# Where the late product, the down projection and the K' units stand within a period

## What was changed

In TensorE's loop the late product and the down projection stand directly behind the row transposes, ahead of K' unit 8. The first gate and up stand behind units 8 and 9 and are followed by the first transposes of the probabilities; units 10 to 12 follow, then the second gate and up with the second transposes, then 13 to 15. ScalarE's loop takes its copies in the same new order. VectorE, GpSimd and the DMA queue are as before.

```diff
 # TensorE
                 fill(n, 7)
                 if live(n, 1):
                     transpose_xq(n - 1)
-                fill(n, 8)
                 if live(n):
                     late(n)
                 if live(n, 2):
                     down(n - 2)
+                fill(n, 8)
+                fill(n, 9)
                 if live(n, 1):
                     gate_up(n - 1, 0)
-                fill(n, 9)
+                if live(n):
+                    prob_transposes(n, 0)
                 fill(n, 10)
-                if live(n):
-                    prob_transposes(n, 0)
                 fill(n, 11)
+                fill(n, 12)
                 if live(n, 1):
                     gate_up(n - 1, 1)
                 if live(n):
                     prob_transposes(n, 1)
-                fill(n, 12)
                 fill(n, 13)
 # ScalarE
                 if live(n, 1):
                     take_xq(n - 1)
                 take(n, 8)
+                take(n, 9)
                 if live(n, 1):
                     tanh(n - 1, 0)
-                take(n, 9)
+                if live(n):
+                    take_probs(n, 0)
                 take(n, 10)
-                if live(n):
-                    take_probs(n, 0)
                 take(n, 11)
+                take(n, 12)
                 if live(n, 1):
                     tanh(n - 1, 1)
                 if live(n):
                     take_probs(n, 1)
-                take(n, 12)
                 take(n, 13)
```

More of the change, by code:

```diff
@@ L557, in _ @@
                     down(n - 2)
+                fill(n, 8)
+                fill(n, 9)
                 if live(n, 1):
                     gate_up(n - 1, 0)
-                fill(n, 9)
-                fill(n, 10)
                 if live(n):
                     prob_transposes(n, 0)
+                fill(n, 10)
                 fill(n, 11)
+                fill(n, 12)
                 if live(n, 1):
@@ L694, in _ @@
                 take(n, 8)
+                take(n, 9)
                 if live(n, 1):
                     tanh(n - 1, 0)
-                take(n, 9)
-                take(n, 10)
                 if live(n):
                     take_probs(n, 0)
+                take(n, 10)
                 take(n, 11)
+                take(n, 12)
                 if live(n, 1):
```

## The computation

```python
# attention: 16 heads of 64, causal and key mask
q, k, v = norm(x) @ Wq, ctx @ Wk, ctx @ Wv
dots = where(causal | mask, -max, q_h @ k_h.T / 8)
x = x + concat_h(softmax(dots) @ v_h) @ Wo + bo
# feed-forward: hidden 512, ternary weights, rows rounded to 8 bits
n = norm(x)
x = x + bit(silu(bit(n, w_gate)) * bit(n, w_up), w_down)
```

## Where the time went without the edit

| | |
|---|---|
| time, median of 3 runs | 748.62 us (747.3 to 749.07) |
| profiled execution, time / span | 748.02 / 746.2 us |
| TensorE matmuls busy | 712.4 us (95%) |
| VectorE / ScalarE / GpSimd busy | 577.6 / 508.8 / 325.6 us |
| chain that ended last | TensorE 91%, issue 3%, DMA 2% |
| granted TensorE clock, mean | 0.986 |

### Profiler output for the unedited kernel

One profiled execution on the slowest core, in us unless ns is written; L12 is line 12 of the kernel. 1 busy time (PEld: TensorE's weight loads), 2 busy tenths in 40 slices (PEclk: granted clock), 3 DMA queues, 4 the chain that ended last, 5 costly groups with the idle time before them and its releaser, 6 DMA issues.

```text
span 746.2 us, 19521 instructions
## 1 busy us (share of the span) xinstructions
PE 712.4 (95%) x7770; PEld 429.1 (58%) x7802; DVE 577.6 (77%) x1442; ACT 508.8 (68%) x899; POOL 325.6 (44%) x324
## 2 busy tenths in 40 slices
PE   5999999999999999999999999999999999999862
PEld 4765666565556655555566565556665655566431
DVE  4556787888788888878878787878878887877773
ACT  3666767867676777667776876667678676766551
POOL 1032544455445434553453445445444554444431
PEclk9999999999999999999999999999999999999995
DMA  6201012021211202020121112021120311111111
GB/s 201 77 2 30 16 23 57 16 66 22 58 24 35 53 13 61 22 65 17 38 51 22 51 24 64 18 59 27 26 54 15 66 23 29 24 32 28 23 22 28
DMA packets 71942, 29.50 MB, mean 40 GB/s; under 512 B 36264, under 2 KB 71340, under 8 KB 71852
## 3 DMA queue, kind: packets, MB, share of 16 engines
q1 hardware_dynamic: 71852, 28.25, 16.3%
HBM read 15.66 MB, written 4.19 MB: 27 GB/s over the span
## 4 chain that ended last, share of the span: by engine, by line
PE 91%; issue 3%; DMA 2%; POOL 1%; DVE 1%; SPq 1%; ACT 0%; POOLq 0%; another core or an unknown queue 0%; DVEq 0%
PE ps_up L336 14%; PE ps_up L438 8%; PE ps_kv L336 7%; PE ps_low L336 7%; PE ps_a L458 7%; PE ps_b L533 5%; PE ps_up L328 4%; PE ps_up L329 4%; PE ps_up L330 4%; PE ps_low L446 4%; PE ps_a L462 4%; PE ps_u L520 2%; PE ps_low L330 2%; PE ps_kv L329 2%; PE ps_kv L328 2%
## 5 line engine op out<-in xcount | busy, mean ns | idle before, releaser
L581 ACT ACTIVATE vp<-ps_up 128x512 f32<-128x512 f32 x128 | 74.0, 600 | 135.3 <-PE ps_up L336 135.2
L1001 POOL TENSOR_TENSOR hid_b<-hid,neg_round 128x512 bf16<-128x512 f32 x64 | 65.3, 1041 | 182.1 <-ACT hid L581 182.1
L1016 POOL TENSOR_TENSOR prob_up<-prob_up,row_rec 128x512 f32<-128x512 f32 x64 | 65.9, 1051 | 144.2 <-DVE row_rec L839 144.2
L336 PE MATMUL ps_up<-n_w,ct 128*32 128x512 f32 x1024 | 121.7, 592 | 0.0
L581 ACT ACTIVATE kp<-ps_up 128x512 f32<-128x512 f32 x130 | 77.8, 599 | 21.1 <-PE ps_up L330 11.8
L1004 POOL TENSOR_TENSOR prob_up<-prob_up,row_max 128x1024 f32<-128x1024 f32 x32 | 61.2, 1914 | 65.6 <-DVE row_max L824 65.6
L817 DVE TENSOR_TENSOR prob_up<-ps_up,bias_up 128x1024 f32<-128x1024 f32 x32 | 39.2, 1225 | 55.5 <-PE ps_up L438 55.3
L458 PEld LDWEIGHTS ps_a<-vp,prob_t 128*32 128x32 f32 x2048 | 57.2, 110 | 19.4 <-issue 19.4
L336 PE MATMUL ps_kv<-n_w,ct 128*32 128x512 f32 x512 | 66.7, 592 | 0.0
L336 PE MATMUL ps_low<-n_w,ct 128*32 128x512 f32 x512 | 66.7, 592 | 0.0
L336 PEld LDWEIGHTS ps_up<-n_w,ct 128*32 128x32 f32 x1024 | 32.7, 110 | 57.4 <-issue 57.4
(11 more groups left out here) (195 smaller groups left out, 1616.0 us busy)
## 6 DMA issues: line engine op xcount, KB each, us to landing
x_in<-in_x SPq DMA_DIRECT2D x64, 64.0 KB
ctx_in<-in_ctx SPq DMA_DIRECT2D x16, 256.0 KB, 4.7
x_res<-in_x SPq DMA_DIRECT2D x64, 64.0 KB
out<-x SPq DMA_DIRECT2D x64, 64.0 KB
hid_t<-hid_b SPq DMA_TRANSPOSE x64, 3.1
kp<-in_L_xattn_Wk SPq DMA_DIRECT2D x1, 512.0 KB, 3.6
kp<-in_L_xattn_Wq SPq DMA_DIRECT2D x1, 512.0 KB, 4.5
kp<-in_L_xattn_Wv SPq DMA_DIRECT2D x1, 512.0 KB, 5.3
```

What stands on the lines that cost most here:

```text
L336: t = mm(dst[h4 * R:(h4 + 1) * R, :], ct[par][:, col:col + R], n_w[:, h4 % 2, QB * (h4 // 2):QB * (h4 // 2) + QB, :].rearrange("p a e -> p ...
L581: copy = lambda dst, src, **kw: nc.scalar.activation(dst, src, ACT.Copy, **kw)
L1001: p.tensor_tensor(hid_b[:, c, :], hid[:, c, :], neg_round[:].broadcast_to([P, F]), ALU.add).then_inc(hb_ready, 1)
L1016: p.tensor_tensor(prob_up[:, half, :, :], prob_up[:, half, :, :], rows(row_rec[:, 0, :], H, R), ALU.mult).then_inc(normed, 1)
```

## A guess before measuring

The prediction took TensorE to bound the kernel. It added waits of 15 x 0.45 = 6.8 us and about 0.6 us of handover, counting the other terms as nothing, and forecast 756 us, range 752 to 759.5 us.

## On the chip

Change in run time: +0.71%.

The changed kernel took 752.66 us (median of 7 runs, 748.82 to 755.47) beside 747.3 us for the kernel before in the same comparison: ratio 1.0071, 95% interval 1.0046 to 1.0095. By the ratio it is slower by 5.3 us.

A forecast was written before the change was run, and what follows sets the result against it.

The forecast's parts named there:

- TensorE bounds the kernel; a new order gains only by closing a gap and costs where an operation reaches TensorE before its data.: TensorE, whole kernel: busy 712.4 of 746.2 us, almost gapless inside a period; the same matmuls are issued in both orders.
- Even periods lack the data, by 0.45 us, and odd ones have them.: First probability transposes, 0.70 us earlier: GpSimd's half has 0.25 us slack in even periods, 1.17 us in odd ones.
- The wait costs 0.45 us in each of 15 periods, and about 0.6 us in all for handover.: TensorE at the first probability transposes, 15 even periods: waiting for GpSimd costs 6.8 us, plus about 0.6 us handover.
- One resumption of the K' units is saved, and the short matmuls stand in one row; that counts as nothing, or up to 0.1 us either way.: TensorE, each period: one K' resumption fewer, as many short matmuls hiding no weight load; nothing, or 0.1 us either way.
- The later second gate is covered by the gap before the next scores.: Period's end: second gate one K' unit later moves VectorE's and ScalarE's tail 0.70 us, which the gap should cover.

## Review

### Why the prediction was right, and where its terms were off

The main cause of the slowdown is a wait of TensorE for GpSimd in even periods. The change brings the first transposes of the probabilities one K' unit (0.70 us) earlier, and there GpSimd's first normalised half is not yet ready. Even periods grew from 21.45 to 21.78 us. With one VectorE reduction of 0.41 us moved from ahead of the row sums to behind them, the changed kernel's even periods fell to 21.54 us and its time to 747.72 us; with the transposes moved alone in the old kernel, even periods grew to 21.79 us. A smaller cause, 0.085 us in odd periods, is that a K' unit (three matmuls of 512 columns) now follows the down projection directly.

*TensorE bounds the kernel; a new order gains only by closing a gap and costs where an operation reaches TensorE before its data.* The first half was right, with 713.2 of 747.8 us busy. The second was not complete: odd periods grew by 0.085 us with no engine to wait for.

*Even periods lack the data, by 0.45 us, and odd ones have them.* Right. The context split on VectorE stands ahead of the row sums in even periods only, GpSimd starts 14.13 us behind the period's first scores there and 13.21 in odd periods, and the new waits of the transposes' load for GpSimd stand in even periods alone, in 14 of the 15 that the prediction counted; the first one did not grow.

*The wait costs 0.45 us in each of 15 periods, and about 0.6 us in all for handover.* This term was mis-sized: even periods grew by 0.33 us, not by 0.49 (7.4 us over 15). The prediction took the lateness of the weight load, which it had nearly right, for the lateness of the matmul. The load ran 0.23 us ahead of its matmul (419.80 and 420.03 in the kernel before), while TensorE was still busy with the matmul in front, and part of a late load is therefore free: with K' unit 8 put back behind the row transposes, a load 0.16 us later left the matmul at 15.05 us behind the period's scores, where it was 15.04. With the transposes moved alone, undelayed matmuls would have started one K' unit ahead of their old 15.67 us, at 14.97; they started at 15.24. So a load that came 0.50 us late (15.24 against 15.44 - 0.70 = 14.74) made its matmul 0.27 us late, and the four transposes took 0.66 us instead of 0.60, which makes the 0.33. The handover from GpSimd's end to the load was 0.05 us each time, inside that, where the prediction's 0.6 us makes 0.04.

The Trainium skill, page "TensorE: Matmul & The Clock Gate", section "Architectural detail: the array is 16× 32×32, not 1× 128×128", says that TensorE's queue can bring weight loads forward past matmuls in flight. The trace agrees, with the lead of 0.23 us.

*One resumption of the K' units is saved, and the short matmuls stand in one row; that counts as nothing, or up to 0.1 us either way.* The size was within that bound, but the sum should have had it as a cost: 0.085 us in odd periods. It appears wherever a K' unit follows down directly: with late product and down moved alone all periods took 21.53 us, and with K' unit 8 back between the row transposes and the late product, unit 9 behind down, odd periods still took 21.55. Rows that fit: in the old order down's eight short matmuls and the gate behind them took 0.66 us from down's start to the next matmul (399.10 to 399.76 with the transposes moved alone; the gate's load takes 0.10 us), in the new one down and the first K' matmul took 0.74 us (416.06 to 416.80; loads of 0.19 us). That the longer load is the reason is read from these rows; no run changed the load's length by itself.

The price of a resumption could have been read ahead of the change. In the kernel before, K' unit 9 stands behind up and K' unit 11 behind the four short transposes:

```profile
396.97 0.38 PE L520 MATMUL ps_u<-wu_t,xq_t 128*128 128x512 bf16 x1
397.00 0.58 PE L328 MATMUL ps_up<-ct_hi,m_hi 128*128 128x512 f32 x1
397.42 0.39 PE L329 MATMUL ps_up<-ct_lo,m_hi 128*128 128x512 f32 x1
...
398.93 0.48 PE L328 MATMUL ps_kv<-ct_hi,m_hi 128*128 128x512 f32 x1
399.25 0.40 PE L329 MATMUL ps_kv<-ct_lo,m_hi 128*128 128x512 f32 x1
399.48 0.39 PE L330 MATMUL ps_kv<-ct_hi,m_lo 128*128 128x512 f32 x1
```

Behind the short transposes the first K' matmul takes 0.32 us to the second, and the second 0.23 to the third: 0.09 us more. Behind up, a matmul of 512 columns, up and the first K' matmul take 0.45 us together, twice the usual 0.23 and nothing on top. The resumption that the change saves is the one behind up, so it saved nothing. Nor is unit 8's old resumption behind the row transposes a saving: the late product, which stands there now, starts 0.28 us behind the first of them (415.56 to 415.84), where unit 8 started 0.20 us behind it (395.11 to 395.31) and lost its 0.09 us at its second matmul.

*The later second gate is covered by the gap before the next scores.* Right as far as is seen. With the wait taken away, even and odd periods are equal at 21.54 us, and late product and down moved alone give 21.53 with the second gate in its old place among the K' units, so the later gate costs at most 0.01 us.

The sum: 14 even periods x 0.33 = 4.6 us and 14 odd ones x 0.085 = 1.2 us make 5.8; the first period became 0.32 us shorter (24.96 to 24.64), and 5.5 us are left. Measured from the first scores to the last it is 5.6 us, and 5.3 us in the times. The forecast of 7.4 us had a wait too large by 2.8 us, and left out the small term of odd periods and the shorter first period. These errors cancel in part, and that is luck, as is part of where the time fell: the kernel before took 747.3 us in this comparison, 1.3 us less than the 748.62 us to which the forecast added, and the measured 752.66 us is only 0.7 us above the lower end of the forecast's range.

### What to carry to other kernels

Where one engine runs without gaps, an order of work has little to gain, here the 0.09 us that a K' unit's first matmul loses behind short matmuls, and every operand gets a deadline: before a consumer is moved earlier, compare the slack of its operand with the step, in each kind of period, as the odd periods here had 1.17 us and the even ones 0.25. Count the lateness at the matmul, not at its weight load, as a load that runs ahead hides part of it. When a period repeats, measure its length from one fixed instruction to the next: 0.08 us a period was plain there, and neither the busy time nor ten runs resolved it.

### What the runs showed of the hardware that was not expected

The setup's length changes between executions by several microseconds with TensorE's clock. M, the folded matrix that makes K', is computed in the same matmuls of 64x128 (L321) at the same time, about 16 us into the span, in both profiled executions. They took 417 ns before and 272 ns in the changed kernel; duration as min/median/max, then first and last start. First the kernel before, then the changed one:

```profile
L321 PE MATMUL ps_up<-kp x16: 417/417/576, 16.0 to 19.4; 64*128 64x128 f32 x16
```

```profile
L321 PE MATMUL ps_up<-kp x16: 271/272/579, 15.9 to 18.1; 64*128 64x128 f32 x16
```

In the changed kernel's execution the granted clock was 0.50 from 13.5 to 16.7 us, which is 1.2 GHz, and 1.00 from 16.9 us on, which is 2.4 GHz; its K' matmuls followed each other at 0.23 us from the first unit on. In the execution before, the first K' matmuls followed each other at 0.43 us until 25.17 us and at 0.23 us from 25.50 on, near the paces of 512 columns at the two levels. (The profile's granted clock reads 1.00 for that slow stretch too; its first record in this trace stands at 25.4 us, so the pace is taken.) In both, TensorE had stood 3.5 us until 13.25 us for the context's DMA and had then worked without a gap, so the clock rose at different times behind the same activity. Its waits in the setup are nearly the same (4.0, 3.5 and 0.7 us before, 4.0, 3.6, 0.7 and 0.2 after), so the 4.0 us of setup are put down to the clock. They do not come from the changed order: in the five other profiled executions, the kernel before and the four experiments, the first scores came at 36.4 to 36.9 us, with the order of the changed kernel in one of them, and only here at 32.61. The Trainium skill, page "TensorE: Matmul & The Clock Gate", section "What's actually happening", says that the throttled state is the default and that activity releases it; the rise during the setup agrees.
